# Feed-forward of a transformer layer: products of x and of its twist with the first weight, once for a chunk

## The diff under test

For each chunk U = w1 applied to x and V = w1 applied to twist(x) are computed once (kinds `u` and `vv`). V reads x with its blocks of features exchanged and, for half of them, a negated copy of w1 (`nw1`, written once per sample). The first cycle takes gelu of U from PSUM, and ScalarE also copies U to SBUF; VectorE copies V. The second cycle takes gelu of U + c1 V, the third of (1 - c1 c2) U + (c1 + c2) V; both are mixed by VectorE in four groups and activated by ScalarE from SBUF (kind `mix`). Chunks now follow each other instead of alternating in pairs; the fills between a chunk's own layers are the next chunk's `u` and `vv` and the previous chunk's `wo`, in halves. The normalization of the next sample is spread over all four chunks, with `lnorm` ahead of its transposition by some stages. In attention the logarithm is taken of 512 columns at a time, each two products later than it would stand in the list of fills. The buffers of the final sum go from three to two.

```diff
         got.append(("qexp", s, j, w, ch))
+        got.append(("ln1p", s, j, w, ch))
         if ch % 2:
-            got += [("ln1p", s, j, w, ch // 2), ("rope", s, j, w, ch // 2)]
+            got.append(("rope", s, j, w, ch // 2))
...
+            k = 0
+            while k < len(fills):
+                if fills[k][0] == "ln1p":
+                    tail = [fills.pop(k)]
+                    if k < len(fills) and fills[k][0] == "rope":
+                        tail.append(fills.pop(k))
+                    k = min(k + 2, len(fills))
+                    fills[k:k] = tail
+                    k += len(tail)
+                else:
+                    k += 1
...
-        seq = [(0, 0), (1, 0), (0, 1), (1, 1), (0, 2), (1, 2), (2, 0), (3, 0), (2, 1), (3, 1), (2, 2), (3, 2)]
-        def f1(q, it, ob):
-            o.add("f1", s, q, it, ob, bank=o.wbank())
...
-        for i, (q, it) in enumerate(seq):
-            ln = norms(i) if s == 0 else iter(())
-            for ob in range(0 if i == 0 else 3, CK):
-                f1(q, it, ob)
-                emit(next(due, None))
...
+        def unit(kind, q, ob):
+            o.add(kind, s, q, ob, bank=o.wbank())
...
+        def norm(tb):
+            if s == 0:
+                o.add("lnorm", 1, tb)
+                if tb + 1 < TB:
+                    o.add("ldu", tb + 1, 1, bank="u0")
+        def norm_out(tb):
+            if s == 0:
+                o.add("lntr", 1, tb, bank=f"s{tb % 2}")
+        def wo(tb):
+            return [("wo", tb, 0), ("wo", tb, 1)]
+        def vu(kind, q, lo=0, hi=CK):
+            return [(kind, q, ob) for ob in range(lo, hi)]
+        for ob in range(CK):
+            unit("u", 0, ob)
...
+        for q in range(NCH):
+            pool = [vu("vv", 0) + vu("u", 1) + vu("vv", 1, 0, 4), vu("vv", 1, 4) + vu("u", 2) + vu("vv", 2, 0, 2),
+                    vu("vv", 2, 2) + vu("u", 3), vu("vv", 3)][q]
+            def take(n):
+                got, pool[:] = pool[:n], pool[n:]
+                return got
+            b = 4 * q - 4
+            a0, b0, c0, m0 = take(2), take(2), take(1), take(4)
+            if q == 0:
+                e0, a1, b1, c1, m1, e1, a2, b2 = take(2), take(1), take(1), take(1), take(4), take(2), [], []
+            elif q < 3:
+                e0, a1, b1, c1, m1, e1, a2, b2 = wo(b), wo(b + 1)[:1], wo(b + 1)[1:], take(1), take(4), wo(b + 2), wo(b + 3)[:1], wo(b + 3)[1:]
+            elif s:
+                e0, a1, b1, c1, m1, e1, a2, b2 = wo(b), wo(b + 1)[:1], wo(b + 1)[1:], [], wo(b + 2) + wo(b + 3), wo(b + 4), wo(b + 5)[:1], wo(b + 5)[1:]
+            else:
+                e0, a1, b1, c1, m1, e1, a2, b2 = wo(b), wo(b + 1)[:1], wo(b + 1)[1:], [], wo(b + 2), [], wo(b + 3)[:1], wo(b + 3)[1:]
+            phases = ((a0, b0, c0, m0, e0), (a1, b1, c1, m1, e1), (a2, b2, take(len(pool)), [], []))
+            for it in range(3):
+                fa, fb, fc, fm, fe = phases[it]
+                for ob in range(4):
+                    o.add("f2", s, q, it, ob, bank=o.wbank())
...
+                fill(fa)
+                flush()
+                o.add("f3", s, q, it, 0, bank=o.wbank())
+                fill(fb)
+                if it:
+                    norm_out(4 * q + 2 * it - 2)
+                    norm(4 * q + 2 * it - 1)
+                o.add("f3", s, q, it, 1, bank=o.wbank())
...
+                fill(fc)
+                flush(q == 3)
+                if it < 2:
+                    o.add("f4b", s, q, it, bank="pv0")
+                o.add("f4t", s, q, it, bank="pv1")
+                if it < 2:
+                    for g in range(4):
+                        fill(fm[g + 1:g + 2] if it and g else fm[0:2] if it else fm[g:g + 1])
+                        o.add("mix", s, q, it + 1, g)
+                    fill(fe)
+                    if it:
+                        norm_out(4 * q + 1)
+                    flush()
+                    norm(4 * q + 2 * it)
+                else:
+                    norm_out(4 * q + 3)
+                    flush(q == 3)
...
-            elif kind == "f1":
-                s, q, it, ob = key
-                bank, n = at(kind, *key)
-                if ob == 0:
-                    if q == 0 and it == 0:
-                        pe.wait_ge(sem["w1_ld"], 16 * (s + 1))
-                    if it:
-                        pe.wait_ge(sem["ofm_half"], 2 * nth("ofm", s, q, it))
+            elif kind in ("u", "vv"):
+                s, q, ob = key
+                bank, n = at(kind, *key)
+                if q == 0 and ob == 0:
+                    pe.wait_ge(sem["w1_ld"], 16 * (s + 1)) if kind == "u" else pe.wait_ge(sem["negw_done"], s + 1)
                 free(bank, n)
                 for k in range(CK):
-                    rhs = ofm[q % 2][:, k * QT:(k + 1) * QT] if it else xn[:, k * S + q * QT:k * S + (q + 1) * QT]
-                    mm = pe.matmul(pw(bank)[:], w1t[:, k * DM + ob * 128:k * DM + (ob + 1) * 128], rhs, start=(k == 0), stop=(k == CK - 1))
+                    t = k if kind == "u" else (k + 4) % CK
+                    if kind == "vv" and 2 <= t < 6:
+                        lhs = nw1[:, (t - 2) * DM + ob * 128:(t - 2) * DM + (ob + 1) * 128]
+                    else:
+                        lhs = w1t[:, t * DM + ob * 128:t * DM + (ob + 1) * 128]
+                    mm = pe.matmul(pw(bank)[:], lhs, xn[:, k * S + q * QT:k * S + (q + 1) * QT], start=(k == 0), stop=(k == CK - 1))
                 mm.then_inc(sem[f"{bank}_full"], 1)
...
+                    if ob == 0 and it and k in (0, 4, 6):
+                        pe.wait_ge(sem["mixg_done"], 2 * nth("mix", s, q, it, max(1, k // 2)))
+                    if ob == 0 and it == 0 and k in (0, CK - 1):
+                        for kk in ((CK - 3, CK - 2) if k == 0 else (k,)):
+                            hb, hn = at("u", s, q, kk)
...
             elif kind == "ln1p":
-                s, j, w, half = key
+                s, j, w, ch = key
                 n = nth(kind, *key)
-                for ch in (2 * half, 2 * half + 1):
-                    bank, k = at("qk", s, j, w, ch, 0)
-                    act.wait_ge(sem[f"{bank}_free"], k)
-                if n > 2:
-                    act.wait_ge(sem["rope_done"], n - 2)
-                act.activation(mag[n % 2][:], etmp[:], AF.Ln, bias=1.0, scale=1.0).then_inc(sem["ln1p_done"], 1)
+                bank, k = at("qk", s, j, w, ch, 0)
+                act.wait_ge(sem[f"{bank}_free"], k)
+                half = (n - 1) // 2 + 1
+                if half > 2:
+                    act.wait_ge(sem["rope_done"], half - 2)
+                act.activation(mag[half % 2][:, ch % 2 * 512:ch % 2 * 512 + 512], etmp[:, ch % 2 * 512:ch % 2 * 512 + 512], AF.Ln, bias=1.0, scale=1.0).then_inc(sem["ln1p_done"], 1)
...
+            elif kind == "u":
+                s, q, ob = key
+                bank, n = at(kind, *key)
+                act.wait_ge(sem[f"{bank}_full"], n)
+                act.activation(h1[q % 2][:, ob * QT:(ob + 1) * QT], pw(bank)[:], AF.Gelu, bias=sm[:, C_B1 + ob:C_B1 + ob + 1], scale=1.0)
+                act.copy(ut_[q % 2][:, ob * QT:(ob + 1) * QT], pw(bank)[:]).then_inc(sem[f"{bank}_free"], 1)
+            elif kind == "mix":
+                s, q, it, g = key
+                n = nth(kind, *key)
+                act.wait_ge(sem["mix_done"], n)
+                src = mx[g % 2][:] if it == 1 else ut_[q % 2][:, g * 2 * QT:(g + 1) * 2 * QT]
+                for e in range(2):
+                    ob = 2 * g + e
+                    act.activation(h1[q % 2][:, ob * QT:(ob + 1) * QT], src[:, e * QT:(e + 1) * QT], AF.Gelu,
+                                   bias=sm[:, C_B1 + ob:C_B1 + ob + 1], scale=1.0).then_inc(sem["mixg_done"], 1)
...
-                if k > 2:
-                    v.wait_ge(sem["tt_done"], 4 * (k - 2))
-                v.tensor_scalar(cb[q % 2][:], tz[:], cB[:], cA[:], ALU.mult, ALU.add).then_inc(sem["cb_done"], 1)
+                if k > 1:
+                    v.wait_ge(sem["mix_done"], 4 * (k - 1))
+                v.tensor_scalar(cb[it][:], tz[:], cB[:], cA[:], ALU.mult, ALU.add).then_inc(sem["cb_done"], 1)
+                if it:
+                    e = 2 * (k // 2 - 1)
+                    v.wait_ge(sem["cb_done"], k)
+                    v.tensor_mul(alb[:], cb[0][:], cb[1][:]).then_inc(sem["al_step"], 1)
+                    v.wait_ge(sem["al_step"], e + 1)
+                    v.tensor_scalar(alb[:], alb[:], -1.0, 1.0, ALU.mult, ALU.add)
+                    v.tensor_add(cb[1][:], cb[0][:], cb[1][:]).then_inc(sem["al_step"], 1)
...
+            elif kind == "vv":
+                s, q, ob = key
+                bank, n = at(kind, *key)
+                v.wait_ge(sem[f"{bank}_full"], n)
+                v.tensor_copy(vt_[q % 2][:, ob * QT:(ob + 1) * QT], pw(bank)[:]).then_inc(sem[f"{bank}_free"], 1)
+            elif kind == "negw":
+                (s,) = key
+                v.wait_ge(sem["w1_ld"], 16 * (s + 1))
```

(148 more changed lines are left out.)

86 lines of the change are left out of this document (35 added, 51 removed).

## The computation

```python
xn = layernorm(x)                                   # 16 x 2048 x 1024
x + attention(xn) + ffn(xn)

# attention: q_mag = softplus(xn wq), k_mag = softplus(xn wk), each times cos and sin
# of its position, then scores, softmax, values and wo, 16 heads of 64

def _twist(x):
    o_r, o_i, p_r, p_i = jnp.split(x, 4, axis=-1)
    return jnp.concatenate([p_r, -p_i, -o_r, o_i], axis=-1)

gf = _global_net(xn.mean(axis=1, keepdims=True), ...)
out = xn
for _ in range(3):                                   # cycles
    h = gelu(out @ w1 + b1)      # 1024 -> 1024
    h = gelu(h @ w2 + b2)        # 1024 -> 512
    h = gelu(h @ w3 + b3)        # 512 -> 256
    tf = sigmoid(h @ w4 + b4)    # 256 -> 1, one number per token
    coupling = 0.1 + adaptive_range * (0.7 * gf + 0.3 * tf - 0.5) * 2.0
    out = out + coupling * _twist(out)
```

## Baseline

| | us |
| --- | --- |
| time, median of 3 runs | 2227.99 (2212.6 to 2247.51) |
| profiled execution | 2227.25, span 2225.7 on the slowest core |
| spans of the cores | 2201.2 to 2225.7 |
| PE busy | 2025.3 (91%) |
| ScalarE busy | 1493.9 (67%) |
| VectorE busy | 1210.6 (54%) |
| chain that ended last | PE 79%, DVE 8%, issue 5%, ACT 5%, DMA 2% |

### Profiler output for the unedited kernel

One profiled execution on the slowest core, in us unless ns is written; L12 is line 12 of the kernel. 1 busy time (PEld: TensorE's weight loads), 2 busy tenths in 40 slices (PEclk: granted clock), 3 DMA queues, 4 the chain that ended last, 5 costly groups with the idle time before them and its releaser, 6 DMA issues.

```text
span 2225.7 us, 29970 instructions; the slowest of 8 cores (2201.2 to 2225.7 us)
## 1 busy us (share of the span) xinstructions
PE 2025.3 (91%) x9268; PEld 880.5 (40%) x9268; DVE 1210.6 (54%) x1515; ACT 1493.9 (67%) x1776; POOL 30.2 (1%) x38
## 2 busy tenths in 40 slices
PE   3799899999999999879977998999999999999997
PEld 1334334443433444334433443344333434444443
DVE  5645787787776422231236568767766763224224
ACT  3377788899999744434432797898999995444443
POOL 1000000000000000000000000000000000000000
PEclk9878899999999999999998999999999999999998
DMA  8200011011005200331152100000000060004003
GB/s 211 49 9 11 0 20 35 23 39 39 20 1 108 45 29 1 95 95 38 39 132 67 29 11 1 10 10 2 10 10 1 1 133 29 1 1 145 8 1 123
DMA packets 21748, 90.70 MB, mean 41 GB/s; under 512 B 2656, under 2 KB 2912, under 8 KB 20064
## 3 DMA queue, kind: packets, MB, share of 16 engines
q1 hardware_dynamic: 17280, 65.07, 9.7%
q0 software_dynamic: 4320, 23.73, 6.7%
HBM read 95.73 MB, written 16.78 MB: 51 GB/s over the span
## 4 chain that ended last, share of the span: by engine, by line
PE 79%; DVE 8%; issue 5%; ACT 5%; DMA 2%; DVEq 0%; ACTq 0%; SPq 0%
PE ps_s L466 19%; PE ps_pv L483 18%; PE ps_w L531 15%; PE ps_w L450 8%; PE ps_w L544 7%; PE ps_s L584 4%; PE ps_w L436 3%; ACT pt L655 3%; PE ps_w L556 2%; DMA lx<-x 1%; PE ps_w L500 1%; DVE stg L813 1%; DVE yt L933 1%; PE ps_s L424 1%; DVE stg L811 1%
## 5 line engine op out<-in xcount | busy, mean ns | idle before, releaser
L655 ACT ACTIVATE pt<-ps_s 128x1024 bf16<-128x1024 f32 x1024 | 1020.5, 1023 | 180.3 <-PE ps_s L466 162.1
L466 PE MATMUL ps_s<-qe,ke 128*128 128x512 bf16 x2048 | 623.3, 386 | 53.5 <-ACT pt L655 45.7
L483 PE MATMUL ps_pv<-pt,V 128*128 128x512 bf16 x2048 | 626.3, 386 | 20.5 <-DVE stg L811 14.1
L819 DVE RECIPROCAL rec<-stg 64x256 f32<-64x256 f32 x256 | 424.6, 1709 | 2.3
L450 PE MATMUL ps_w<-xn,wqk 128*128 128x512 bf16 x1024 | 325.4, 388 | 6.4 <-DVE V L789 5.9
L466 PEld LDWEIGHTS ps_s<-qe,ke 128*128 128x128 bf16 x2048 | 184.9, 99 | 347.5 <-issue 203.6
L483 PEld LDWEIGHTS ps_pv<-pt,V 128*128 128x128 bf16 x2048 | 201.9, 99 | 286.3 <-issue 73.8
L679 ACT ACTIVATE h<-ps_w,sm 128x512 bf16<-128x512 f32 x144 | 99.1, 688 | 121.0 <-PE ps_w L544 98.6
L436 PE MATMUL ps_w<-wvt,xn 128*128 128x512 bf16 x512 | 150.0, 402 | 10.2 <-DVE V L789 10.2
L857 DVE TENSOR_SCALAR cb<-tz,cB,cA 128x512 bf16<-128x512 f32 x16 | 8.7, 547 | 272.4 <-ACT tz L686 272.4
L450 PEld LDWEIGHTS ps_w<-xn,wqk 128*128 128x128 bf16 x1024 | 101.6, 100 | 135.9 <-issue 33.4
(11 more groups left out here) (123 smaller groups left out, 1568.2 us busy)
## 6 DMA issues: line engine op xcount, KB each, us to landing
ut<-x SPq DMA_DIRECT2D x32, 512.0 KB, 4.3
xt<-x SPq DMA_DIRECT2D x32, 512.0 KB, 5.0
out<-yt SPq DMA_DIRECT2D x32, 512.0 KB, 3.7
lx<-x SPq DMA_DIRECT2D x16, 512.0 KB, 7.8
wqk<-wqk POOLq DMA_DIRECT2D x16, 512.0 KB, 6.1
wvt<-wv POOLq DMA_DIRECT2D x4, 1024.0 KB, 10.5
w1t<-cnw POOLq DMA_DIRECT2D x2, 2048.0 KB, 20.3
gw<-gcw SPq DMA_DIRECT2D x2, 2048.0 KB, 22.1
```

Of the source, the lines that this page charges most:

```text
L466: mm = pe.matmul(ps_s[blk % 2][:, m * 512:(m + 1) * 512], ke[j % 2][hh][:, blk * 128:(blk + 1) * 128], qe[j % 2][hh][:, q0:q0 + 512], star ...
L483: mm = pe.matmul(ps_pv[m][:], V[j // 4][:, at_v:at_v + 128], pt[(n - 1) % 3][:, m * 512:(m + 1) * 512], start=(blk == 0), stop=(blk == TB ...
L655: act.activation(pt[(n - 1) % 3][:], ps_s[blk % 2][:], AF.Exp, bias=-8.0, scale=0.125).then_inc(sem["exp_done"], 1)
L819: v.reciprocal(rec[lo:lo + 64, r * 256:(r + 1) * 256], stg[hi:hi + 64, r * 256:(r + 1) * 256]).then_inc(sem["rcp_done"], 1)
```

## Expected

The prediction took TensorE to set the time in the feed-forward stages. Its terms summed as 2228 - 121 - 35 + 48 - 5 = 2115 us, with a range of 2065 to 2165 us.

## Measured

The kernel now needs 5.1% less time.

The kernel takes 2106.57 us (median of 4 runs, 2093.14 to 2112.63) against 2220.3 us before on the same chip: ratio 0.9485, 95% interval 0.9445 to 0.9525, 5.2% faster. The prediction was 2115 us with 2065 to 2165.

A forecast was written before the change was run, and what follows sets the result against it.

The forecast's parts named there:

- the removed product: Feed-forward stages: two products with w1 per chunk instead of three, one group of 512 matmuls goes, -121 us, all on the path.
- wait before the transpositions of the second sample: First sample's feed-forward stage: normalization issued some stages ahead removes most of TensorE's 35.8 us wait, -25 us.
- 10 for the clock: First sample's feed-forward stage, where one stretch showed a clock of 0.91: -10 us for the clock.
- price of giving up the alternating pairs of chunks: Feed-forward stages: each of 24 cycles, a serial chain of layers bridged by fills, loses 2 us, +48 us.
- The logarithm in halves: Attention: halved logarithms cost ScalarE more fixed time but block the score exponentials for less, -5 us.
- the end of the last chunk: Feed-forward stages: the end of the last chunk was claimed to stay as exposed as before; no time was added.

## Looking back

### Why the prediction was right

The prediction was 2115 us, five terms added to the 2228 us of before; 2106.57 us were measured, against 2220.3 us before. On core 4, whose clock was about the same in both profiles, the span went from 2201.2 to 2084.5 us, -116.7, where the sum had -113. Each term named something that the runs show, but the closeness of the number is in part luck: three terms were off by 8 to 11 us, on both sides.

The main cause is the removed product. One of three products of a chunk with w1 goes, 512 matmuls on an engine that is busy nearly all the time in the feed-forward stages. The trace shows 109.8 us less for these groups, and putting 512 such matmuls back into the new kernel lengthened its two feed-forward stages by 102.7 us (51.0 and 51.7) on one core and by 97.9 us in the mean of all eight. The prediction had -121 us, 0.238 us each, which is too much for two reasons. The rows that it took the price from include stretches at a lower clock: while core 4 was granted 1.00, from 1848 to 2148 us of before, 744 such matmuls were busy for 169.6 us, 0.228 us each. And the busy time of a group counts its last matmul to the end, while the next group already runs. Eight of these matmuls show 1.89 us, but the next group starts 1.72 us after them (core 4 of before: start, us, engine, operation):

```profile
2154.78 1.89 PE L531 MATMUL ps_w<-ofmB,w1t 128*128 128x512 bf16 x8
2156.50 3.62 PE L584 MATMUL ps_s<-woT,ai 128*128 128x512 bf16 x16
```

That is 0.215 us each, or 110 us for 512.

The wait before the transpositions of the second sample was read as avoidable, and it was. The prediction took 25 us off for it and 10 for the clock. The trace shows 35.8 us of wait gone but for 0.3. In that stage busy time fell by 66.7 us, 12.2 more than in the second sample's stage with the same products removed; that much came from the clock and other groups, which no run separates. With the normalization put back directly before its transposition the wait was 37.8 us and the stage 28 us longer. The reason given, that the normalization is issued some stages ahead, is needed but incomplete: in the old order, issuing it one product group ahead, less far than in the new one, won 10 us, and 13.9 us of waits moved to the PSUM bank that the final sums hold. That the new order spreads the transpositions over all cycles is not what removes the wait: with them spread and nothing ahead it was back in full, and in the old order only the first of four in close succession waited (4.70 us at 1065 us, the next three not at all). Why the bank is free in time in the new order, where the final sums are also split and placed elsewhere, stays open.

The price of giving up the alternating pairs of chunks was put at 2 us for each of 24 cycles, +48 us. The trace has 53 us of new waits in the two stages (31.2 and 21.9), where there were 3. Their mechanism is the one named: VectorE needs 2.0 us for a group of the third cycle's mix, and fills run out, most of all in the first sample's last chunk, where one wait is 8.4 us. There VectorE also began with that cycle's coefficient only 3.9 us after ScalarE's tanh was done, held by a normalization of the second sample and parts of final sums. How the waits act was not foreseen. With TensorE freed from waiting for the mixed activations, all work kept, nothing was won, because TensorE then waited 18.2 us in one stage for a bank: ScalarE works in order, and the gelus that free banks stand behind those that wait for VectorE. With the mix left out altogether, the two stages were 49 us shorter. So the price is that of the mix on VectorE and ScalarE together, of which the waits of the second layer are only where it shows. A mixing operation of 1,024 bf16 columns took 0.69 us. The Trainium skill ("VectorE: DVE Perf Modes", section "The perf-mode tier table") has two-tensor operations in bf16 reach twice the basic rate and not four times. That page of the Trainium skill also gives (N+151)/0.96 ns for a two-tensor addition in fp32 (section "The TRN2 errata"); put in with the 512 cycles that 1,024 columns take at twice the rate, it is an estimate of 0.691 us, and the trace agrees.

The logarithm in halves was put at -5 us and is worth more. The two attention stages are 12.7 us shorter (9.4 and 3.3); undone, it cost 16 us in the stages (9.7 and 6.2) and 9 us in the medians. The score products' wait for an exponential went from 24.5 to 6.0 us in one attention stage, and with the logarithms whole again it was 24.5. ScalarE now blocks for 0.635 us at a time instead of 1.057, and each logarithm stands two products later; the two were not undone apart. Waits for VectorE's copies out of PSUM rose from 7.3 to 11.1 us and gave a part back. The two durations put a column at 0.82 ns and what is left of a logarithm at 0.21 us. The Trainium skill ("ScalarE: Activation LUTs", section "Rules for kernel authors") budgets about 0.83 ns for an element, and the trace agrees. Its fixed part of about 0.3 us is stated for a bias that is a pointer operand, while the logarithm's bias is the constant 1, so the 0.21 us do not test it.

That the end of the last chunk stays as exposed as it was is right for the second sample's last wait, 8.3 us in both kernels for the final sums; there another of 6.8 us now stands before it, while the one of 8.3 us in the first sample fell to 0.8. Whether the 6.8 us come from the final sum's two buffers in place of three was not tested. The prediction had 11 us too much for the products, 10 too little for the wait before the transpositions and 8 to 11 too little for attention; these errors cancel in part.

### To carry to other kernels

Where an engine is busy nearly all the time, work removed from it is worth nearly its full price even when waits of half that size come in; price it at full clock, from the start of one group to the start of the next and not by the group's busy time. A wait taken away without the work behind it moves to the next resource of the engine that works in order, here from the mixed activations to the PSUM banks, so look at the whole queue that feeds the wait. A large difference between two stages that received the same change points to a second cause: here the change was worth 79 us in one stage and 25 in the other, in the main because only one also lost an old wait of 35.8 us, with its lower clock; of the rest, 14 us lie in the waits for final sums, which fell by 7.5 us in the one and rose by 6.8 in the other.

### What was not expected of the hardware

Short waits cost little or no clock here. From 844 to 994 us core 4 of the kernel after was granted 1.00 in all three windows of 50 us, busy for 45.94 to 46.88 of 50; its waits there were at most 1.7 us. A wait of 2.4 us in the first sample's first chunk, up to 820.5 us, went with a clock of 0.84 from 818 to 822 us and 0.73 from 822 to 826; the wait at the same place in the second sample, 2.8 us, left the clock at 1.00. In 994 to 1044 us, with the wait of 8.4 us, it was 0.88, and with the normalization put directly before its transpositions, waits up to 9.9 us, the whole stage had 0.93 against 0.97. Of the two levels, 1.2 and 2.4 GHz, the six matmuls behind the wait of 8.38 us ran at the lower one, with 0.50 granted from 1036.5 to 1040 us.
